# VectorE's steps unrolled, a group's routing spread over eight steps, and the row scatter three steps later

**Profiler page.** The page is one execution under the profiler, slowest core; times in us unless marked ns, Lnnn a source line. Parts: engine busy times, 40 slices in busy tenths (PEclk is TensorE's granted clock), DMA queues, the critical chain, the costliest instruction groups (busy, mean ns, idle before and its releaser), DMA issues.

```text
span 805.4 us, 22328 instructions
## 1 busy us (share of the span) xinstructions
PE 663.6 (82%) x6232; PEld 576.0 (72%) x6232; DVE 559.1 (69%) x1931; ACT 433.3 (54%) x1068; POOL 429.0 (53%) x562
## 2 busy tenths in 40 slices
PE   3799999989989989889899600799999999999600
PEld 2577877777767767677677400799999999999600
DVE  6367688787867867767878535566667666666388
ACT  1366656767656657557577422455555555555300
POOL 0333434767647646647668776155555555555500
PEclk9999999999989989989999855799999999999955
DMA  3110211212106115115122013122222222222199
GB/s 84 27 40 16 48 17 20 69 32 68 38 21 170 34 28 167 40 24 134 32 38 68 27 49 102 51 78 75 75 76 78 76 77 78 75 77 74 52 315 310
DMA packets 82084, 59.65 MB, mean 74 GB/s; under 512 B 34914, under 2 KB 75620, under 8 KB 82020
## 3 DMA queue, kind: packets, MB, share of 16 engines
q1 hardware_dynamic: 63552, 36.57, 18.0%
q0 software_dynamic: 8704, 17.91, 6.9%
q10 hardware_dynamic: 9764, 4.47, 1.9%
HBM read 30.46 MB, written 23.41 MB: 67 GB/s over the span
## 4 chain that ended last, share of the span: by engine, by line
PE 67%; issue 11%; DVE 9%; POOL 5%; DMA 3%; SPq 2%; DVEq 1%; ACT 1%; POOLq 0%
PE pair_ps L1241 16%; PE pair_ps L1101 5%; PE s_ps L1068 5%; PE s_ps L1230 4%; PE s_ps L1232 4%; PE s_ps L1231 4%; PE av_ps L1117 4%; PE s_ps L1091 4%; PE av_ps L1114 3%; PE misc_ps L1188 2%; POOL routed L528 2%; PE misc_ps L1142 2%; PE misc_ps L1217 2%; PE misc_ps L1149 2%; DVE xs L1027 2%
## 5 line engine op out<-in xcount | busy, mean ns | idle before, releaser
L544 POOL DMA_INDIRECT expert_out<-late,row_now x144 | 142.2, 988 | 119.9 <-DVE late L1003 95.9
L667 ACT ACTIVATE late<-s_ps,late 128x256 f32<-128x256 f32 x288 | 112.8, 474 | 73.4 <-PE s_ps L1232 73.4
L528 POOL DMA_INDIRECT routed<-nrow x128 | 128.5, 1004 | 33.1 <-issue 33.1
L1241 PE MATMUL pair_ps<-late 128*128 128x128 f32 x1152 | 140.1, 275 | 0.0
L497 POOL TENSOR_TENSOR rstd<-mean_var,half_power 128x2 f32<-128x2 f32 (+1 forms) x69 | 49.2, 713 | 167.0 <-DVE mean_var L848 166.4
L1241 PEld LDWEIGHTS pair_ps<-late 128*128 128x128 f32 x1152 | 134.8, 192 | 0.1
L708 DVE TENSOR_REDUCE mx<-s_ps 128x8 fp32r<-128x616 f32 x128 | 102.1, 798 | 42.6 <-PE s_ps L1068 30.8
L588 ACT ACTIVATE pt<-pair_ps 128x512 f32<-128x512 f32 x128 | 76.4, 597 | 66.0 <-PE pair_ps L1101 64.2
L1230 PE MATMUL s_ps<-km 128*128 128x256 f32 x288 | 88.4, 307 | 0.0
L1101 PE MATMUL pair_ps<-ident,p 128*128 128x128 f32 x512 | 82.9, 286 | 0.2 <-ACT pt L588 0.2
L1231 PE MATMUL s_ps<-km 128*128 128x256 f32 x288 | 82.5, 286 | 0.0
(11 more groups left out here) (164 smaller groups left out, 1484.9 us busy)
## 6 DMA issues: line engine op xcount, KB each, us to landing
late<-routed SPq DMA_DIRECT2D x72, 129.0 KB, 2.1
late<-expert_out SPq DMA_DIRECT2D x16, 512.0 KB, 5.7
km<-kst SPq DMA_DIRECT2D x256, 19.2 KB
xs<-in_x SPq DMA_DIRECT2D x8, 512.0 KB
arena<-in_L_ffn_W SPq DMA_DIRECT2D x2, 2048.0 KB
out_x<-xs ACTq DMA_DIRECT2D x16, 256.0 KB, 5.9
expert_out<-late,row_now POOLq DMA_INDIRECT x144
routed<-nrow POOLq DMA_INDIRECT x128, 2.4
```

The source lines that it names most:

```text
L528: nc.gpsimd.indirect_dma_start(out=routed, out_offset=bass.IndirectOffsetOnAxis(ap=nrow[:, d, c, D + 1:D + 2].bitcast(I32), axis=0), in_=n ...
L544: nc.gpsimd.indirect_dma_start(out=expert_out, out_offset=bass.IndirectOffsetOnAxis(ap=row_now[:, u, s_:s_ + 1], axis=0), in_=yb[:, u, s_, ...
L667: nc.scalar.activation(hT[:, v, c, :], st_ps[:, v, c // 2, (c % 2) * TILE:(c % 2 + 1) * TILE], ACT.Gelu_apprx_tanh, bias=wbuf[:, v, O_B1 + ...
L1241: last = nc.tensor.matmul(pair_ps[:, u, s_ * D:(s_ + 1) * D], hT[:, u, c, s_ * 128:(s_ + 1) * 128], wbuf[:, u, O_W2 + c * D:O_W2 + (c + 1) ...
```

**Timings so far.**

| what | us |
|---|---|
| median of three runs | 803.63 |
| the profiled execution's own time | 807.19 |
| its span | 805.4 |
| TensorE, VectorE, ScalarE, GpSimd busy over the span | 663.6, 559.1, 433.3, 429.0 |
| TensorE busy in 109 to 159 us (straight code, granted clock 1.00) | 47.85 of 50 |
| TensorE busy in 213 to 271 us (one turn of the loop, granted clock 0.91) | 52.71 of 58 |
| TensorE busy in 480 to 520 us (between the stages, granted clock 0.57) | 12.04 of 40 |

**Task.**

```
x  [64,128,128] f32; ctx [64,77,64] f32; 16 heads of 8
def reference(x, ctx, ...):
    # gated cross attention
    q = layernorm(x) @ Wq + bq; k = ctx @ Wk + bk; v = ctx @ Wv + bv      # per batch row, 16 heads
    a = softmax(q k^T / sqrt(8)) v @ Wo + bo
    x = x + tanh(g_xattn) * a
    # gated mixture of experts: 8 experts, top 2, hidden 512
    n = layernorm(x)
    gates = softmax(n @ Wg + bg); s, i = top_k(gates, 2); s = s / (sum(s) + 1e-8)
    y = sum over the two chosen experts e of s_e * (gelu(n @ W1[e] + b1[e]) @ W2[e] + b2[e])
    return x + tanh(g_ffn) * y
```

**Patch.** VectorE's loop becomes straight code for all steps; the other engines keep a loop, of three turns instead of four. The routing of a group takes one to five short operations in each of eight steps, part of them late in the step, in place of up to six in a row. GpSimd's scatter of a row is 21 steps behind instead of 18, and has eight row buffers instead of four. The first weights are fetched early and split an expert at a time in steps 16 to 24. The arithmetic is the same.

```diff
-    ROWS_DEEP = 4
+    ROWS_DEEP = 8
-        LAST_STEP = B + 18
+        LAST_STEP = B + 21
+        SPLIT = 16
-        START = 3
+        START = 4
         def has_group(k, u):
-            return (u >= 5 or u <= 1) and (not isinstance(k, int) or 0 <= group(u, k // XB) < B // XB)
+            return not isinstance(k, int) or 0 <= group(u, k // XB) < B // XB
@@ sync: the weights are fetched earlier, W1 and its copy on a semaphore of their own
-                    sp.dma_start(place, W1.rearrange("e d f -> d e f")).then_inc(experts_in, 16)
+                    sp.dma_start(place, W1.rearrange("e d f -> d e f")).then_inc(w1_in, 16)
-                if c in (9, 11, 13, 15):
-                    load_experts((c - 9) // 2)
+                if c in (2, 3, 5, 7):
+                    load_experts((2, 3, 5, 7).index(c))
@@ gpsimd
-                if has(k, 18):
-                    b = k - 18
-                    _, _, d, _ = row_of(u, turn, 18)
+                if has(k, 21):
+                    b = k - 21
+                    _, _, d, _ = row_of(u, turn, 21)
@@ scalar
-                if has(k, 17):
-                    g, j, d, uses = row_of(u, turn, 17)
-                    act.wait_ge(route, g * ROUTE + ROUTE)
+                if has(k, 20):
+                    g, j, d, uses = row_of(u, turn, 20)
+                    act.wait_ge(route, g * ROUTE + 24)
                     at(act, scattered[d], uses * 32)
...
+                if isinstance(k, int) and SPLIT <= k < SPLIT + E:
+                    e = k - SPLIT
+                    if e == 0:
+                        act.wait_ge(w1_in, 32)
+                    nc.scalar.activation(experts[:, e, 0:F].bitcast(F32R), experts[:, e, 0:F], ACT.Copy).then_inc(w1_high, 1)
             steps(act, step)
-            act.wait_ge(experts_in, 16 * (3 + 2 * FC))
-            nc.scalar.activation(experts[:, :, 0:F].bitcast(F32R), experts[:, :, 0:F], ACT.Copy).then_inc(w1_split, 1)
@@ vector: routing(g), five steps, becomes routing_mid(g) and routing_end(g), eight steps
-                def routing(g):
+                def routing_mid(g):        # where routing(g) was called
                     if u == 5:
                         ...                # logits: max, subtract (as before)
                     if u == 6:
                         ...                # sum of probs, reciprocal
-                        (probs * 1/sum, top 1, is_equal, * ranks: four more operations)
+                    if u == 7:             # top 1, is_equal
-                    if u == 7:
-                        (max, is_equal, probs - 2 * onehot, top 2, is_equal, * ranks)
+                    if u == 0:             # max, is_equal
+                    if u == 1:             # top 2, is_equal
-                    if u == 0:
-                        (max, is_equal, chosen, top)
+                    if u == 2:             # max, is_equal
+                    if u == 3:             # onehot * place
-                    if u == 1:
-                        (onehot * place, slot, two label copies, scale_now, shift_now)
+                    if u == 4:             # scale_now, shift_now
+                def routing_end(g):        # called late in the step, after turned(k - 1, 0)
+                    # u 6: probs * 1/sum; 7: * ranks; 0: probs - 2 * onehot; 1: * ranks;
+                    # 2: chosen, top; 3: slot; 4: the two label copies
...
-                if has_group(k, u) and u == 1:
+                if has_group(k, u) and u == 3:
                     places(group(u, turn))
...
-                if has(k, 17):
-                    g, j, d, uses = row_of(u, turn, 17)
+                if has_group(k, u):
+                    routing_end(group(u, turn))
+                if has(k, 20):
+                    g, j, d, uses = row_of(u, turn, 20)
                     dve.wait_ge(route, g * ROUTE + ROUTE)
...
+                if SPLIT < k <= SPLIT + E:
+                    e = k - SPLIT - 1
+                    dve.wait_ge(w1_high, e + 1)
+                    low = w1_low[:, e * F:(e + 1) * F]
+                    nc.vector.tensor_tensor(low.bitcast(F32R), low, experts[:, e, 0:F], ALU.subtract).then_inc(w1_split, 1)
...
-            steps(dve, step)
+            for k in range(FIRST, LAST_STEP):
+                step(k, k % XB, k // XB)
...
-            dve.wait_ge(experts_in, 16 * (3 + 2 * FC))
-            dve.wait_ge(w1_split, 1)
-            low = w1_low.rearrange("p (e f) -> p e f", e=E)
-            nc.vector.tensor_tensor(low.bitcast(F32R), low, experts[:, :, 0:F], ALU.subtract).then_inc(w1_split, 1)
-            dve.wait_ge(w1_split, 2)
+            dve.wait_ge(experts_in, 16 * (1 + 2 * FC))
+            dve.wait_ge(w1_split, E)
@@ tensor: counts(g) in step u == 3 instead of u == 1 (both places)
```

More of the change, by code:

```diff
@@ L248, in flamingo @@
         wg_in = sem("wg_in")
+        w1_in = sem("w1_in")
         experts_in = sem("experts_in")
@@ L259, in flamingo @@
         xg_in = [sem(f"xg_in{u}") for u in range(2)]
+        w1_high = sem("w1_high")
         w1_split = sem("w1_split")
@@ L635, in step @@
                     nc.scalar.activation(probs[:, :, :], shifted[:, :, :], ACT.Exp).then_inc(gate_exp, 1)
-                if has(k, 17):
-                    g, j, d, uses = row_of(u, turn, 17)
-                    act.wait_ge(route, g * ROUTE + ROUTE)
+                if has(k, 20):
+                    g, j, d, uses = row_of(u, turn, 20)
+                    act.wait_ge(route, g * ROUTE + 24)
                     at(act, scattered[d], uses * 32)
-                    nc.scalar.activation(nrow[:, d, :, 0:D], xs[:, k - 17, :].unsqueeze(1).broadcast_to([T, 2, D]),
+                    nc.scalar.activation(nrow[:, d, :, 0:D], xs[:, k - 20, :].unsqueeze(1).broadcast_to([T, 2, D]),
                                          ACT.Identity, bias=shift_now[:, j:j + 1],
@@ L738, in routing @@
                         nc.vector.reciprocal(group_stat[:, :], group_stat[:, :]).then_inc(route, 1)
-                        dve.wait_ge(route, first + 4)
-                        nc.vector.tensor_tensor(probs[:, :, :], probs[:, :, :], over_experts(group_stat[:, :]),
-                                                ALU.mult).then_inc(route, 1)
+                    if u == 7:
                         dve.wait_ge(route, first + 5)
@@ L746, in routing @@
                                                 ALU.is_equal).then_inc(route, 1)
-                        dve.wait_ge(route, first + 7)
-                        nc.vector.tensor_tensor(onehot[:, :, 0, :], onehot[:, :, 0, :], ranks, ALU.mult).then_inc(route, 1)
-                    if u == 7:
+                    if u == 0:
                         dve.wait_ge(route, first + 8)
@@ L754, in routing @@
                                                 ALU.is_equal).then_inc(route, 1)
-                        dve.wait_ge(route, first + 10)
-                        nc.vector.scalar_tensor_tensor(out=probs[:, :, :], in0=onehot[:, :, 0, :], scalar=-2.0,
-                                                       in1=probs[:, :, :], op0=ALU.mult, op1=ALU.add).then_inc(route, 1)
+                    if u == 1:
                         dve.wait_ge(route, first + 11)
@@ L762, in routing @@
                                                 ALU.is_equal).then_inc(route, 1)
-                        dve.wait_ge(route, first + 13)
-                        nc.vector.tensor_tensor(onehot[:, :, 1, :], onehot[:, :, 1, :], ranks, ALU.mult).then_inc(route, 1)
-                    if u == 0:
+                    if u == 2:
                         dve.wait_ge(route, first + 14)
@@ L770, in routing @@
                                                 ALU.is_equal).then_inc(route, 1)
+                    if u == 3:
+                        dve.wait_ge(route, first + 20)
+                        nc.vector.tensor_tensor(onehot[:, :, :, :], onehot[:, :, :, :],
+                                                place[:, :, :].unsqueeze(2).broadcast_to([T, XB, 2, E]),
+                                                ALU.mult).then_inc(route, 1)
+                    if u == 4:
+                        at(dve, row_x, g * XB)
+                        nc.vector.tensor_copy(scale_now[:, :], rstd[:, bass.ds(g * XB + 5, XB), 0]).then_inc(route, 1)
+                        nc.vector.scalar_tensor_tensor(
+                            out=shift_now[:, :], in0=mean_var[:, bass.ds(g * XB + 5, XB), 0, 0], scalar=-1.0,
+                            in1=rstd[:, bass.ds(g * XB + 5, XB), 0], op0=ALU.mult, op1=ALU.mult).then_inc(route, 1)
+                def routing_end(g):
+                    first = g * ROUTE
+                    if u == 6:
+                        dve.wait_ge(route, first + 4)
+                        nc.vector.tensor_tensor(probs[:, :, :], probs[:, :, :], over_experts(group_stat[:, :]),
+                                                ALU.mult).then_inc(route, 1)
+                    if u == 7:
+                        dve.wait_ge(route, first + 7)
```

(25 more changed lines are left out.)

**Estimate beforehand.** The prediction took TensorE as the bound in straight code (busy 47.85 of 50 us), with VectorE's loop returns adding stalls. Its terms, -18.4 - 1.5 - 4 + 1 + 7.6 - 1 = -16.3 us, gave 787 us, range 779 to 797.

**Effect.** The kernel now needs 2.3% less time.

The changed kernel takes 784.09 us (median of four, 783.24 to 784.61) where the kernel before takes 802.98 us (median of four): a ratio of 0.9767, 95% interval 0.9738 to 0.9795, or 18.7 us less by the ratio (18.9 by the medians). That is inside the forecast range and 2.9 us under the forecast 787 us. One bound of such an interval is some 2.4 us away, so differences of 2 us between kernels are not clear of noise.

What follows compares the result with a forecast made beforehand.

Steps and rivals of the forecast that it cites:

- A return costs 6.1 us: Attention stage: each of VectorE's three returns to its loop's start costs 6.1 us; unrolling removes all three, 18.4 us.
- the loop's exit: End of VectorE's loop in the attention stage: unrolling saves perhaps 1.5 us there.
- Half stall, half clock: At each VectorE return: about half of the 6.1 us is the stall, the rest the clock, mean 0.91 instead of 1.00.
- The other engines' returns: Loops TensorE and ScalarE keep: strongest slower risk, the same 3 us shows there; chance of slower overall 0.05.
- The 809 us: Whole kernel's time if the other engines' loops show the stall: returns save nothing, the longer tail remains; about 809 us.
- The spread routing: Attention steps: shorter runs of dependent operations beside a TensorE already 96% busy save 4 us over eight groups, an estimate.
- The longer tail: Behind GpSimd's last norm: 18 rows written instead of 15, 2.52 us each, 7.6 us more, all on the path to the experts.
- the fills: Ahead of the experts: with eight buffers VectorE's labels finish earlier and the fills no longer come last, 1 us back.
- The split: Moved from the gap before the experts to steps 16 to 24: gains little at the gap, costs about 1 us.

**Why the prediction was right.**

The main cause of the 18.7 us is that VectorE's loop is gone. With VectorE unrolled and nothing else changed, the kernel took 0.9767 of the time before, 18.7 us less, the same as the whole change. The other parts cancel: the later scatter with its longer tail and the early split cost about what the spread routing gives.

- **A return costs 6.1 us: right.** I read it as the difference between eight steps with a return (57.7 us) and eight without (51.6), three times, with 1.5 us for the loop's exit: 19.9 us. Unrolling alone gave 18.7. In the traces the four steps with a return fell from 33.3 to 26.9 us, three times, and those with the exit from 28.4 to 26.5. Putting the loop back into the changed kernel, with two returns, cost 9.8 us, and 11.8 us from step 6 to 58 of its trace.
- **Half stall, half clock: right.** At the first return TensorE is idle for about 3.2 us, then busy without a gap at a granted clock of 0.50 for 4 us and 0.82 for the next 4, which is 1.2 GHz for most of that time, and lacks 2.7 us of work there. At the third return it was 3.1 us and 3.4 us. The Trainium skill, "TensorE: Matmul & The Clock Gate", Part 1, has the same two levels, the lower one when TensorE has been idle; this trace agrees with it.
- **What the stall itself is.** VectorE waited for no semaphore that the profile shows, and in straight code the same instructions came without the wait. At each of the three stalls there is a transfer of code: the kernel before shows one on an instruction queue in 224.6 to 226.6 us, one in 282 to 284.2 and one in 339.5 to 341.5, and two more within 5 us behind each. Unrolling VectorE alone took this queue from 42 transfers to 32 and left the other instruction queue at 22; putting its loop back into the changed kernel took the first from 34 to 42 and left the other at 27. So this queue carries code of VectorE, perhaps of other engines too, and more of it with the loop. Such transfers come in straight code too, with no wait beside them (one at 228 us with VectorE unrolled). That code loading is what VectorE waits for fits all of this, but no row ties the end of a stall to a transfer, so it is not shown. The Trainium skill, "Runtime: NRT & Kernel Launch", section "Instruction fetch mechanics", says that a taken branch to code outside the two pages held has to fetch its target before execution goes on, while straight code is fetched ahead. The trace agrees as far as 3.3 us at each return and none in the straight code go; it doesn't show why the other engines' returns cost so little.
- **The other engines' returns: the risk did not come.** I named it as the strongest way to a slower kernel that TensorE and ScalarE would show the same stall once VectorE's was gone. With VectorE alone unrolled, while both still returned three times, the granted clock was 1.00 from 200 to 410 us and no wait of TensorE for VectorE was over 1.2 us. The 809 us that I gave for this case were a little high: without the returns and the exit my terms give 803.6 - 4 + 1 + 7.6 - 1 = 807.2 us.
- **The spread routing was put too low, 4 us; it gives 7 to 9.** With everything of the change but the routing packed again, the kernel took 6.7 us more by ratios, 8.2 by medians and 9.2 in the traces. The step that failed was to take TensorE's 96% busy, read over one stretch of 50 us, as the limit. In the steps with packed routing TensorE waited up to 1.3 us at a time for the logits that VectorE adds behind the routing, 9.0 us in 200 to 410 us; spread, 0.2 us of that were left.
- **The longer tail: right in mechanism and size.** GpSimd writes 18 rows instead of 15 behind its last norm, 44.5 us instead of 36.9. Three more steps of lag added 8.0 us to that stretch. Of the net cost, I had 7.6 - 1 = 6.6 us for the lag together with the fills; in the traces it is 5.7 us, since with eight buffers the fills leave the path and give 1.9 us, not 1 (from the last row's second write to the first tile asked for, 5.0 us before and 3.1 us after).
- **The split: 1 us, as far as the traces show.** It was not tried alone. It gives nothing visible at the gap: in the changed kernel TensorE still waits 42.9 us for the first tile, and VectorE has the first weights ready 12 us before it. In steps 18 to 26, where it now runs, the kernel with everything but the spread routing takes 52.2 us and the one with VectorE unrolled alone 50.9 us, 1.3 us more; the earlier fetch of the weights and the later scatter fall there too.

By the ratios unrolling gives -18.7 us, lag, buffers and split together +6.7 and spreading -6.7. These are steps from one kernel to the next, so they must add up to the whole -18.7 us; only their sizes are evidence. The forecast had -19.9, +7.6 and -4, together -16.3. The spreading is the term that was mis-sized, by 2.7 us at the least; the other two differ by about 1 us each, within noise and in opposite directions, so that the total came close is in part luck.

**What to carry to other kernels.**

Look for a wait with no releaser that comes once per turn at the same instruction, and price it by comparing turns, not by its own length: here the 3.3 us wait cost 6.1 us, since TensorE came back at half its clock. Unroll the engine that shows it first, and alone; the others kept their loops here at 0.4 us a return or less. When a lag grows behind an engine that works without a pause to the end of the stage, count its items behind the last shared step: three more rows of two writes each were 7.6 us here, about as much as the spread routing they made room for.

**What was not expected of the hardware.**

- A short wait can cost clock in one kernel and not in another. In the loop before, TensorE was busy 2.74 of 4 us in 212 to 216 us, and the granted clock of the next 4 us was 0.72; with VectorE unrolled it was busy 2.79 of 4 us in 220 to 224 us, waiting for the same reason, and the clock stayed at 1.00. Why is open.
- The first steps of the same work differ by up to 4.5 us between the traces of the six kernels: the value projection of step 6 begins at 55.2 us in two of them, at 57.8 in the changed kernel, 58.2 in the kernel before and with the routing packed, and 59.75 with VectorE alone unrolled. The rows show TensorE's pace as what differs. Up to 32.3 us all six agree within 0.1 us. Then the same twelve matmuls take these times (start us, length us), in the changed kernel and under it with its scatter three steps further behind:

```profile
34.19 1.15 PE L1092 MATMUL s_ps<-km,qst 32*128 32x312 f32 x12
```

```profile
33.41 0.71 PE L1092 MATMUL s_ps<-km,qst 32*128 32x312 f32 x12
```

TensorE gets to its full pace just behind 32.3 us in the two short traces, near 39 us in the changed kernel, 40 us in the kernel before and 43 us with VectorE alone unrolled. Until then its matmuls take as long as those in stretches with a granted clock of 0.50 (a pair at L1115 takes 0.87 us, as the same pair of the kernel before does at 229.94 us in such a stretch, against 0.51 us at full pace), though the granted clock reads 1.00 in these stretches as well. There is one trace of each kernel, so whether this belongs to the kernel or to the single execution is not shown. Differences of 3 us between traces are best checked for it before they are explained.
